# Units of 512 keys in a cross-attention kernel: the maxima's row and the last key tile moved up, five banks in the last group, all values projected ahead of the loop

## The edit

Units have 512 keys in place of 448, so that a group has 13 (12 full and one of 128 keys) in place of 14, and a unit is what a pair is. Pass 1 runs five units ahead in place of four. `STEPS` takes the single tile before the last full pair; its two heads share one bank and one activation, and `max_row` of the next group stands between their logits. In the last group's pairs the entries go round five banks: the ring's three and two of pass 1, whose work is over by then. The sums of groups 1 to 6 come behind the loop. All 13 value blocks are projected ahead of the loop; before, three of them came in its first steps. The first two units of the context are loaded separately, the bias of the queries is added only when the queries are projected, and VectorE scales the key weights first. The diff, cut:

```diff
-CHUNKS = 7
-CK = S // CHUNKS
-U = 2 * CHUNKS
-UK = S // U
+UK = 512
+U = -(-S // UK)
+CK = 2 * UK
+CHUNKS = -(-S // CK)
...
-PAIRS = 13
-NT = 4
+NT = UK // P
 COLS = 2 * T
-RING = 3
+PAIRS = U
 PROBS = 8
 KBUF = 3
-AHEAD = 4
+AHEAD = 5
 LAG = 2
-FIRST_VALUES = 4
+FIRST_VALUES = 3
 SPLIT1 = 4 * CK
-PER_SLOT = 2 * PAIRS + 1
-LAST_E = PER_SLOT * GROUPS - 1
+
 
 ORDER = [(x.rstrip("0123456789"), int(x.lstrip("kvmqx") or 0)) for x in (
-    "k0 k1 x k2 q0 k3 q1 k4 k5 k6 m0 k7 m1 k8 v0 m2 k9 m3 k10 v1 m4 k11 m5 k12 v2 m6 k13 m7 v3 "
-    "m8 v4 m9 v5 m10 v6 m11 v7 m12 v8 m13 v9 m14 m15").split()]
+    "k0 k1 x k2 q0 k3 q1 k4 k5 m0 k6 m1 k7 m2 k8 m3 v0 k9 m4 k10 m5 v1 k11 m6 v2 k12 m7 v3 m8 v4 m9 v5 m10 v6 m11 v7 "
+    "m12 v8 v9 m13 v10 v11 m14 v12").split()]
 UNITS = [x for x in ORDER if x[0] in "kv"]
 FIRST_PASS1 = sum(1 for x in ORDER[:ORDER.index(("m", 1))] if x[0] in "kv")
 UNIT_BANK = []
 for n in range(len(UNITS)):
     allowed = (4, 5, 6, 7) if UNITS[n][0] == "v" else (4, 5, 6, 2, 3) if n < 5 else (4, 5, 6)
     UNIT_BANK.append(min(allowed, key=lambda b: max([m for m in range(n) if UNIT_BANK[m] == b], default=-1)))
+FIRST_ISSUED = sum(1 for x in ORDER if x[0] == "m")
+POOL_SPLITS = [3, 5, 7, 9, 11]
+DVE_SPLITS = [u for u in range(U) if u not in POOL_SPLITS]
+
+
+STEPS = list(range(PAIRS - 2)) + [PAIRS - 1, PAIRS - 2]
+LATE_V = {}
+ENTRIES = [("max", 0)]
+for g in range(GROUPS):
+    for i, p in enumerate(STEPS):
+        if p == PAIRS - 1:
+            ENTRIES += [("max", g + 1)] * (g < GROUPS - 1) + [("pair", g, p, 0)]
+        else:
+            ENTRIES += [("pair", g, p, s) for s in range(2)]
+        if g == 0 and i in LATE_V:
+            ENTRIES.append(("values", LATE_V[i]))
+ENTRY = {x: n for n, x in enumerate(ENTRIES)}
+ENTRY_BANK = []
+for n, x in enumerate(ENTRIES):
+    allowed = (4, 5, 6, 2, 3) if x[:2] == ("pair", GROUPS - 1) else (4, 5, 6)
+    ENTRY_BANK.append(min(allowed, key=lambda b: (max([m for m in range(n) if ENTRY_BANK[m] == b], default=-1),
+                                                  allowed.index(b))))
 WARM = 8
-V_BLOCKS = 10
-LATE_V = [(40, 4), (44, 4), (48, 1)]
...
-        def load_context(engine, c):
-            engine.dma_start(ctxT[:, CK * c:CK * c + CK], ctx_in[:, CK * c:CK * c + CK]).then_inc(ctx_in_s[c], 16)
+        def load_context(engine, k, u):
+            engine.dma_start(ctxT[:, k], ctx_in[:, k]).then_inc(ctx_in_s[u], 16)
...
+            sp.dma_start(wa[:, 0:A_WV], a_in[:, 0:A_WV]).then_inc(a_in_s, 16)
+            for c in range(1, CHUNKS):
+                load_context(sp, chunk(c), 2 * c)
+                if c == 2:
+                    sp.dma_start(wa[:, A_WV:A_WQ], a_in[:, A_WV:A_WQ]).then_inc(wv_in, 16)
...
-            for u in range(1, U, 2):
-                n = u // 2
-                k = slice(UK * u, UK * u + UK)
+            for n, u in enumerate(POOL_SPLITS):
                 pool.wait_ge(k_read, u + 1)
-                nc.gpsimd.tensor_copy(kparts[:, 0, k], kf[:, n % 2, :]).then_inc(khi_odd, 1)
-                pool.wait_ge(khi_odd, n + 1)
-                nc.gpsimd.tensor_tensor(kparts[:, 1, k], kf[:, n % 2, :], kparts[:, 0, k],
-                                        ALU.subtract).then_inc(klo_odd, 1)
+                nc.gpsimd.tensor_copy(kparts[:, 0, keys(u)], kf[:, n % 2, :]).then_inc(khi_pool, 1)
+                pool.wait_ge(khi_pool, n + 1)
+                nc.gpsimd.tensor_tensor(kparts[:, 1, keys(u)], kf[:, n % 2, :], kparts[:, 0, keys(u)],
+                                        ALU.subtract).then_inc(klo_pool, 1)
             pool.wait_ge(q_part, 1)
             nc.gpsimd.tensor_tensor(
...
+                    src = bank(ENTRY_BANK[e])
+                    if n == NT:
+                        act.wait_ge(ring_full, e + 1)
+                        nc.scalar.activation(probs[:, q % PROBS, s, :, :], src.rearrange("p (i n) -> p i n", n=COLS),
+                                             ACT.Exp, scale=SUB ** -0.5 / MSCALE).then_inc(ring_read, 1)
+                    elif s == 0:
+                        act.wait_ge(ring_full, e + 1)
+                        nc.scalar.activation(probs[:, q % PROBS, :, 0, :],
+                                             src[:, 0:2 * COLS].rearrange("p (s n) -> p s n", n=COLS),
+                                             ACT.Exp, scale=SUB ** -0.5 / MSCALE).then_inc(ring_read, 1)
 
             def save_sums(g):
                 act.wait_ge(probs_free, PAIRS * (g + 1))
...
+            nc.vector.tensor_scalar(wk16[:, :], a_("wk"), SCALE_IN, None, ALU.mult).then_inc(wk_done, 1)
...
+            def query_bias(g0, g1):
+                for s in range(2):
+                    pe.matmul(q_psum(g0, g1)[rows(s), :, :], pick[:, KROWS * s:KROWS * s + KROWS],
+                              a_("bq")[:, g0:g1].unsqueeze(2).to_broadcast([P, g1 - g0, T]),
+                              start=False, stop=False, skip_group_check=True)
 
             def project_queries(g0, g1):
 
+                query_bias(g0, g1)
                 for g in range(g0, g1):
...
+            def entry_free(e):
+
+                b = ENTRY_BANK[e]
+                used = [m for m in range(e) if ENTRY_BANK[m] == b]
+                if used:
+                    pe.wait_ge(ring_read, used[-1] + 1)
+                elif b >= 4:
+                    bank_read(pe, b)
+                else:
+                    pe.wait_ge(p1_empty, U * GROUPS)
+
+            def max_row(g, between=None):
+
+                e = ENTRY["max", g]
+                entry_free(e)
                 if g == 0:
-                    bank_read(pe, 4 + e % RING)
                     pe.wait_ge(id16_done, 1)
                     pe.wait_ge(idm_done, 1)
-                else:
-                    pe.wait_ge(ring_read, e - RING + 1)
-                dst = ring[:, e % RING, 0:COLS]
+                dst = bank(ENTRY_BANK[e])[:, 0:COLS]
...
+            def last_tile(g):
+
+                e = entry(g, PAIRS - 1, 0)
+                entry_free(e)
+                logits(g, PAIRS - 1, 0, 0).then_inc(first_head, 1)
+                if g < GROUPS - 1:
+                    max_row(g + 1)
+                else:
+                    sums(pe, 0)
+                pe.wait_ge(first_head, g + 1)
+                logits(g, PAIRS - 1, 1, 0).then_inc(ring_full, 1)
...
-                        last = pe.matmul(sums_ps[row:row + 2 * VW, :, :], vall[:, t, g, :],
-                                         probs[:, q % PROBS, :, i, :], start=(t < 4), stop=(t >= KT - 5),
-                                         skip_group_check=True)
+                        last = pe.matmul(sums_ps[row:row + 2 * VW, :, :], vall[:, t, g, :], probs[:, q % PROBS, :, j, :],
+                                         start=(i == 0), stop=(i == PAIRS - 1), skip_group_check=True)
                     else:
-                        for j in range(4):
-                            row = BLK * ((t + j) % 4)
-                            k = slice(T * (j % 2), T * (j % 2) + T)
-                            last = pe.matmul(sums_ps[row:row + 2 * VW, j // 2, k], vall[:, t, g, :],
-                                             probs[:, q % PROBS, j // 2, i, k], start=False, stop=True,
+                        for a in range(4):
+                            row = BLK * a
+                            k = slice(T * (a % 2), T * (a % 2) + T)
+                            last = pe.matmul(sums_ps[row:row + 2 * VW, a // 2, k], vall[:, t, g, :],
+                                             probs[:, q % PROBS, a // 2, 0, k], start=False, stop=False,
                                              skip_group_check=True)
                 last.then_inc(probs_free, 1)
 
...
-            pe.wait_ge(pick_done, 1)
-            for g0, g1 in ((0, 1), (1, GROUPS)):
-                for s in range(2):
-                    pe.matmul(q_psum(g0, g1)[rows(s), :, :], pick[:, KROWS * s:KROWS * s + KROWS],
-                              a_("bq")[:, g0:g1].unsqueeze(2).to_broadcast([P, g1 - g0, T]),
-                              start=False, stop=False, skip_group_check=True)
...
-            issued = 1 + max(u for k, u in ORDER if k == "m")
-            waiting, used = [], 0
+            issued = FIRST_ISSUED
+            waiting = []
             for g in range(GROUPS):
-                for p in range(PAIRS):
+                for i, p in enumerate(STEPS):
                     if g == 0:
-                        ready = 0 if p < FIRST_VALUES else min(2, p - LAG + 1 - used)
-                        target = issued + 1 + (p % 4 == 3)
+                        ready = 0 if i < FIRST_VALUES else min(2, len(waiting) - LAG + 1)
+                        target = issued + 1 + (i % 4 == 3)
                     else:
-                        ready = (1, 1, 0, 2)[p] if p < 4 else 1
-                        target = U * (g + 1) + AHEAD + (p + 1) * U // PAIRS
-                    if p == 0:
-                        pe.wait_ge(ring_read, row_entry(g) + 1)
```

(115 more changed lines are left out.)

137 lines of the change are left out of this document (63 added, 74 removed).

## The computation

```python
q = query @ qw.T + qb            # 64 tokens, query is layernorm(x)
k = key @ kw.T + kb              # 6272 tokens of context
v = value @ vw.T + vb
q1, q2 = (q[..., :sd], q[..., sd:])
k1, k2 = (k[..., :sd], k[..., sd:])
a1 = jax.nn.softmax(jnp.einsum('bhtd,bhsd->bhts', q1, k1) * SCALING, axis=-1)
a2 = jax.nn.softmax(jnp.einsum('bhtd,bhsd->bhts', q2, k2) * SCALING, axis=-1)
attn_output = jnp.einsum('bhts,bhsd->bhtd', a1 - lam * a2, v)
...
x = x + cross attention; x = x + self attention(layernorm(x)); x = x + experts(layernorm(x))
```

## Where the time went without the edit

| what | value |
|---|---|
| median of three runs | 209.91 us (206.27 to 209.97) |
| profiled execution, its own time | 206.92 us |
| its span | 205.1 us |
| TensorE (PE) busy | 188.6 us, 92% of the span |
| VectorE (DVE) busy | 146.9 us, 72% |
| ScalarE (ACT) busy | 134.5 us, 66% |
| busy from 65 to 155 us: PE, DVE, ACT (of 90) | 85.4, 80.2, 75.5 us |
| shifted queries of the first group ready | 37.1 us + 0.27 us |
| last copy of the sums (end of the loop) | 174.70 us + 0.37 us |
| granted TensorE clock | full in all slices |

### Its profile

One profiled execution on the slowest core, in us unless ns is written; L12 is line 12 of the kernel. 1 busy time (PEld: TensorE's weight loads), 2 busy tenths in 40 slices (PEclk: granted clock), 3 DMA queues, 4 the chain that ended last, 5 costly groups with the idle time before them and its releaser, 6 DMA issues.

```text
span 205.1 us, 5762 instructions
## 1 busy us (share of the span) xinstructions
PE 188.6 (92%) x2468; PEld 99.4 (48%) x2468; DVE 146.9 (72%) x202; ACT 134.5 (66%) x272; POOL 86.0 (42%) x80
## 2 busy tenths in 40 slices
PE   7999999889889989999989999998997999887993
PEld 2254668644344434444434444444443466554882
DVE  5459788699898989989979979998980010355373
ACT  2265544767778968968977986996898867122330
POOL 6465568002099999878999990000000000101000
PEclk9999999999999999999999999999999999999999
DMA  6953139993993162253353004000000020000000
GB/s 198 415 152 55 28 51 100 222 415 105 378 274 114 17 245 54 80 151 138 102 136 127 3 3 157 3 0 3 0 3 5 2 54 0 0 3 2 3 3 6
DMA packets 6073, 19.53 MB, mean 95 GB/s; under 512 B 1952, under 2 KB 2720, under 8 KB 5664
## 3 DMA queue, kind: packets, MB, share of 16 engines
q1 hardware_dynamic: 4528, 13.79, 22.7%
q0 software_dynamic: 1232, 4.46, 7.3%
q10 hardware_dynamic: 288, 0.92, 1.5%
HBM read 14.31 MB, written 3.25 MB: 86 GB/s over the span
## 4 chain that ended last, share of the span: by engine, by line
PE 65%; DMA 10%; ACT 7%; issue 7%; DVE 5%; SPq 4%; POOL 1%; POOLq 0%; ACTq 0%; DVEq 0%
PE acc L1087 21%; PE ring L1071 16%; PE p L1042 9%; ACT probs L871 6%; DMA key_parts<-kparts 6%; PE ring L1002 5%; SPq L698 3%; DVE mx L930 3%; DMA wa<-a_in 2%; PE p L387 2%; DMA kst<-key_parts 2%; PE p L409 2%; PE ring L409 1%; PE p L1002 1%; PE acc L409 1%
## 5 line engine op out<-in xcount | busy, mean ns | idle before, releaser
L930 DVE TENSOR_REDUCE mx<-p 128x2 f32<-128x896 f32 x112 | 119.0, 1089 | 13.8 <-PE p L1042 10.8
L871 ACT ACTIVATE probs<-ring 128x512 f32<-128x512 f32 (+1 forms) x208 | 108.4, 574 | 25.6 <-PE ring L1071 22.3
L1071 PE MATMUL ring<-qmax,kst 64*128 64x128 f16 x784 | 62.3, 219 | 4.7 <-ACT probs L871 4.1
L1087 PE MATMUL acc<-probs,vall 128*18 128x256 f32 x768 | 58.3, 385 | 0.4
L1071 PEld LDWEIGHTS ring<-qmax,kst 64*128 64x128 f16 x784 | 34.1, 94 | 49.1 <-ACT probs L871 41.7
L1042 PE MATMUL p<-kst,qraw 64*128 64x448 f16 x224 | 45.3, 353 | 2.8 <-DVE mx L930 1.9
L569 POOL TENSOR_TENSOR rstd<-veps,power 64x1 f32<-64x1 f32 x3 | 1.7, 557 | 67.6 <-DVE veps L577 65.3
L797 POOL TENSOR_SCALAR ctxT<-ctxT 128x1024 f32<-128x1024 f32 (+1 forms) x9 | 23.6, 2623 | 7.1 <-DMA ctxT<-w_in 6.6
L1042 PEld LDWEIGHTS p<-kst,qraw 64*128 64x128 f16 x224 | 15.9, 93 | 15.3 <-issue 5.6
L1087 PEld LDWEIGHTS acc<-probs,vall 128*18 128x18 f32 x768 | 14.3, 96 | 11.1 <-issue 1.5
L789 POOL DMA_DIRECT2D ctxT<-w_in x9 | 5.6, 619 | 16.7 <-DMA key_parts<-kparts 14.6
(11 more groups left out here) (198 smaller groups left out, 168.7 us busy)
## 6 DMA issues: line engine op xcount, KB each, us to landing
kst<-key_parts SPq DMA_DIRECT2D x12, 392.0 KB, 4.3
ctxT<-w_in POOLq DMA_DIRECT2D x8, 512.0 KB, 4.5
ctxT<-ctx_in SPq DMA_DIRECT2D x5, 448.0 KB, 7.4
key_parts<-kparts SPq DMA_DIRECT2D x1, 1792.0 KB, 11.1
key_parts<-kparts SPq DMA_DIRECT2D x1, 1344.0 KB, 12.6
ctxT<-ctx_in ACTq DMA_DIRECT2D x2, 448.0 KB, 5.0
kst<-kparts SPq DMA_DIRECT2D x14, 56.0 KB, 2.2
wb<-b_in SPq DMA_DIRECT2D x1, 614.5 KB, 10.2
```

The source lines that it names most:

```text
L871: nc.scalar.activation(probs[:, q % PROBS, s, 0:n, :], ring[:, e % RING, 0:n * COLS].rearrange("p (i n) -> p i n", n=COLS), ACT.Exp, scale ...
L930: nc.vector.tensor_reduce(mx[:, g % 2, :, u], p1[:, n % 2, :, 0:UK], AX.X, ALU.max).then_inc(p1_empty, 1)
L1071: return pe.matmul(ring[:, entry(g, p, s) % RING, COLS * i:COLS * i + COLS], kst[tile(s), g % KBUF, P * t:P * t + P], qmax[tile(s), g % 2, :],
L1087: last = pe.matmul(sums_ps[row:row + 2 * VW, :, :], vall[:, t, g, :], probs[:, q % PROBS, :, i, :], start=(t < 4), stop=(t >= KT - 5), ski ...
```

## Measured

The edit cost 4.0% of the run time.

The changed kernel takes 214.89 us (median of 4 runs, 213.8 to 216.39); the kernel before, run beside it, 208.53 us. The ratio is 1.040, with a 95% interval of 1.026 to 1.054: slower, where faster was forecast. The profiled execution took 216.39 us, its span is 214.5 us. The granted clock was 0.967 on average, against 0.999 in the profile before; in other executions of the kernel before, those run beside the experiments, it was 0.974 to 0.999, so that profile is one of its best.

A forecast was written before the change was run, and what follows sets the result against it. A 16.5 us group period was taken as VectorE's 15.25 us of reductions, about 0.2 us of combined maximum and a gap; 6.3, 1.5 and 0.5 us make about 8 off 205.1 us of span, to 197; predicted 200.3 us, range 196 to 205.

The forecast's parts named there:

- With the row one full pair earlier and units five ahead, 1 us of a gap of 1.2 us goes, 6.3 us in six groups.: Group boundaries in the main loop: VectorE's 1.21 us wait loses 1 us; with 0.1 us from reductions, 6.3 us over six groups.
- 13 reductions of a group cost 0.1 us less than 14.: VectorE in each group: 12 full reductions and a short one take 15.0 to 15.3 us, some 0.1 us less than before.
- Moving the sums behind the loop gains 1.5 us: 3.8 us less in the loop, 2.3 us more behind it.: Last group: six sums move behind the loop, partly hidden behind the last copy; 1.5 us gained.
- Three more value blocks ahead of the loop are taken out of the first group again, and 0.5 us is gained by the earlier start.: Ahead of the loop: blocks add about 2.4 us, regained in the first group, kept at some 18 us; net 0.5 us gained.
- The way to the other side: First group loses 3 us to longer reductions and late keys, nearly full engines hold 16.3 us: 210 us; slower had 0.03.

## Review

### Why the prediction was wrong

The forecast was 200.3 us, faster; measured were 214.89 us against 208.53 us, a ratio of 1.040 (1.026 to 1.054).

**The main cause, worth 5.6 us in the loop: the short step stands in the wrong place.** Once per group comes a short step, with the row of maxima and the single key tile. It holds 0.66 us of work for ScalarE (0.27 and 0.39 us) but a full share for TensorE. The change puts it ahead of the last full pair. Between it and ScalarE's next full bank TensorE then does two value blocks, a pass-1 unit and the logits, without a pause, and ScalarE waits 1.38 us. Behind the last full pair one value block less lies between, and the wait is 0.71 us. With the order put back alone, on the changed kernel with its third group's keys loaded directly, the period fell from 16.81 to 16.20 us, the loop got 5.63 us shorter, and spans at the same mean clock are 204.2 to 204.8 us in place of 210.1 to 210.4 us (ratios to the kernel before, each on its own chip: 1.012 and 0.997). And with the order left, but without value block and pass-1 unit in the short step, the period was 16.31 us: it is this work of TensorE that makes the wait.

**The second cause, worth 2.8 us between the medians: TensorE waits for the third group's keys, and its clock falls.** In the profiled execution it stood still for 2.00 us until 55.44 us, and then ran at half clock to about 63 us. With these keys stacked straight from SBUF the wait and the half clock went, the first two groups took 4.1 us less, and the ratio was 1.012 in place of 1.040 (medians 212.09 and 214.89 us). The two causes together are more than the loss of 6.4 us, since the rest of the change gives some back (the period with the order put back is 16.20 us against 16.57 us before): without them the kernel is as fast as before, 0.997 (0.992 to 1.002). The wait isn't there in every execution; with only the sums moved back the keys came in time in the profiled one. Not run was the change with the order alone put back.

Point by point:

- *With the row one full pair earlier and units five ahead, 1 us of a gap of 1.2 us goes, 6.3 us in six groups.* This step failed, and it is the largest part of the error. With the keys in time, the second group took 17.06 us (15.96 before) and the next five 16.81 us each (16.57 before): 2.3 us more over six groups where 6.3 us less was forecast. I took the gap for a wait for the row of maxima. But in the changed kernel ScalarE waits only 0.27 us for that row; what comes late is the next full bank. The trace of the kernel before has it already. Behind the short step TensorE does, without a pause, a value block and two pass-1 units, and then the logits for which ScalarE waits 1.04 us until 107.07 us:

```profile
105.65 0.63 PE L1087 MATMUL acc<-probs,vall 128*18 128x256 f32 x8
...
106.21 0.55 PE L1042 MATMUL p<-kst,qraw 64*128 64x448 f16 x4
...
106.59 0.39 PE L1071 MATMUL ring<-qmax,kst 64*128 64x128 f16 x8
```

- *13 reductions of a group cost 0.1 us less than 14.* Right: a full one takes 1.222 us, where 1.22 was estimated, and by the page's means 13 of them add up to 15.1 us against 15.25 us before. But VectorE waits 20.4 us in all in place of 13.8 us, so this was never the term that counts.
- *Moving the sums behind the loop gains 1.5 us: 3.8 us less in the loop, 2.3 us more behind it.* The loop's part was right: 3.8 us less, as the run with the sums put back shows (22.24 and 18.45 us for the last group). The part behind the loop measured 3.3 to 4.2 us (tails of 34.4 and 34.7 us against 31.1 and 30.5 us). Of this about 2.1 us is what was forecast: in the changed kernel the last sum ends 3.16 us behind the last copy, in the kernel before 1.03 us. The rest comes behind the sums, where the clock is at half from about 183 to 190 us. In sum nothing.
- *Five banks in the last group* had no term of their own. What they are worth isn't known: the run with three changed the short step of that group as well, and its last group took 18.63 in place of 18.45 us.
- *Three more value blocks ahead of the loop are taken out of the first group again, and 0.5 us is gained by the earlier start.* The first half held: of two runs with the keys direct, the one with the three blocks (and the sums) back starts the loop 2.7 us earlier (37.59 and 40.25 us), but the second group only 0.2 us earlier (56.01 and 56.17 us). The second half didn't: the changed kernel's loop starts 3.4 us later, and in the run with the order put back, whose marks compare with those of before, the second group starts at 56.86 us against 56.06 us, 0.8 us later. The 16 reductions of 1.22 us that were to keep the first group at 18 us multiply to 19.5 us; it took 16.94 us there.
- *The way to the other side* was named: late keys in the first group, 3 us, and a period of 16.3 us because three engines are nearly full. The late keys came, 4.1 us in the first two groups of the profiled execution, priced without the clock. A longer period came too, 16.81 us, but not for that reason: with the order put back it is 16.20 us, with the same units and the same engines. The profile before showed a warning, a wait of 0.89 us for the same DMA up to 53.66 us; the clock stayed full behind it.

The clock was no term of the forecast, as the profile before had it full in every slice. The Trainium skill, "TensorE: Matmul & The Clock Gate", section "Loop structure matters more than you think", has the pattern of a matmul loop that waits for a DMA and then runs at the lower clock. This trace agrees in that order of events, with 2.00 us of waiting and then a granted clock of 0.50.

### What to carry to other kernels

A step that gives the consumer little work but takes the producer its full share can drain a short ring; here it did in both places where it was tried (waits of 0.71 and 1.38 us). Moving it moved the gap, and what counted was how much of the producer's other work lay between it and the next full bank. So count, in order, what the in-order engine does between two buffers of the waiting one, before saying that a wait is for the thing that was moved. And a wait of TensorE that a change may lengthen is a term to be priced twice, with its length and with the clock behind it: here 0.89 us left the clock full, and 2.00 us were followed by half the clock.

### What the runs showed of the hardware

The clock also falls where TensorE is hardly idle. The changed kernel with direct keys has, right behind the loop, 28 matmuls with nine columns each, in one row of its timeline (start, us, engine, line, what):

```profile
175.59 3.76 PE L414 MATMUL p<-wb,accs 128*128 128x9 f32 x28
```

Its stretches there (from:to, length, busy time and instructions of TensorE, its weight loads, VectorE, ScalarE and GpSimd, then the granted clock, DMA share and GB/s):

```profile
175.00:177.50 2.50, 2.47 (x25) 2.05 (x26) 0.00 (x0) 0.37 (x1) 0.00 (x0) 1.00 0.00 0
177.50:180.00 2.50, 2.50 (x17) 2.14 (x17) 0.58 (x2) 0.00 (x0) 0.00 (x0) 0.65 0.00 0
180.00:182.50 2.50, 2.50 (x16) 1.95 (x16) 0.46 (x3) 0.00 (x0) 0.00 (x0) 0.50 0.00 0
182.50:185.00 2.50, 2.50 (x9) 1.09 (x9) 0.80 (x4) 0.26 (x1) 0.58 (x1) 0.50 0.00 0
```

TensorE counts as busy for 2.47 of 2.50 us and more, and has the half clock from about 178 to 185 us. All five profiled kernels with this block behind the loop show such a fall. The one with only the sums back, which has no such block, shows a shorter one (0.69 and 0.63 in two stretches), so the block isn't the only way to it, and what brings it isn't shown. With the keys direct, the sums back between the pairs and the last value blocks back in the loop, the same place in the profiled execution, in the same view, has gaps and the full clock:

```profile
177.50:180.00 2.50, 1.11 (x19) 0.45 (x19) 0.00 (x0) 1.46 (x3) 0.00 (x0) 1.00 0.00 0
180.00:182.50 2.50, 2.34 (x22) 1.75 (x22) 0.99 (x4) 0.00 (x0) 0.00 (x0) 1.00 0.00 0
```

That program isn't safe from a lower clock either: its six executions had a mean clock of 1.000, 0.999 and four times 0.976 to 0.984, with spans of 209.6 and 209.8 us for the first two and 212.2 to 212.5 us for the others; where in these the clock fell, no trace shows. The busy share alone doesn't tell which clock TensorE has: it was 99 to 100% beside either. The Trainium skill, "Perfetto Trace Analysis", section "Identifying the Most-Contended Engine", warns that matmul busy time is no measure of how close TensorE is to its peak, and this trace agrees, with a busy share of 100% at half clock.
